# A two-layer sandwich block on 8 cores: six token tiles' attention product kept in DRAM and their residual rebuilt later, the low-rank product on four row groups

**Profiler page.** How to read it: one execution, slowest core, us unless ns; L and a number is a source line. 1 busy time by engine, 2 the same in 40 slices (tenths; PEclk the granted TensorE clock), 3 DMA queues, 4 the chain that set the end, 5 groups by cost and what they waited for, 6 DMA issues and landing times.

```text
span 1050.0 us, 22850 instructions; the slowest of 8 cores (1042.3 to 1050.0 us)
## 1 busy us (share of the span) xinstructions
PE 976.0 (93%) x9168; PEld 864.9 (82%) x9168; DVE 462.4 (44%) x793; ACT 323.0 (31%) x932; POOL 87.2 (8%) x164
## 2 busy tenths in 40 slices
PE   2569999999999999999997889999999999999994
PEld 1458888887888888888986778888888888888884
DVE  6986666686666677765765520000000000003444
ACT  4961111111111111112755542222222222225554
POOL 0021000000000000000010002011111110010010
PEclk9659999999999999999998999999999999999997
DMA  8999999999999999998999955954433445557899
GB/s 274 326 272 254 257 249 240 245 250 251 264 252 231 229 247 260 255 260 219 305 233 288 276 106 79 166 82 81 64 64 68 67 67 81 83 86 254 296 314 335
DMA packets 40505, 216.03 MB, mean 206 GB/s; under 512 B 5184, under 2 KB 5712, under 8 KB 22736
## 3 DMA queue, kind: packets, MB, share of 16 engines
q0 software_dynamic: 21392, 82.36, 44.5%
q1 hardware_dynamic: 16704, 117.51, 33.8%
q10 hardware_dynamic: 2304, 14.69, 3.4%
HBM read 250.76 MB, written 31.46 MB: 269 GB/s over the span
## 4 chain that ended last, share of the span: by engine, by line
PE 79%; DMA 12%; DVE 3%; issue 3%; ACT 1%; DVEq 0%; SPq 0%; ACTq 0%
PE pm L327 76%; DMA stage<-mw 5%; DMA xmid<-stage 4%; DMA stage<-x 3%; DMA mo<-x 1%; PE pm L387 1%; DVE bnst L465 1%; DVE psj L489 1%; PE pt L313 1%; ACT fm L782 0%; PE pk L364 0%; PE pk L321 0%; ACT wr L853 0%; DVE fm L616 0%; DVEq L904 0%
## 5 line engine op out<-in xcount | busy, mean ns | idle before, releaser
L327 PE MATMUL pm<-wr,fm 128*128 128x256 bf16 x7936 | 890.7, 274 | 1.9 <-DVE wr L503 1.2
L327 PEld LDWEIGHTS pm<-wr,fm 128*128 128x128 bf16 x7936 | 773.7, 98 | 94.8 <-issue 3.2
L789 ACT ACTIVATE junk<-mo 128x256 bf16<-128x256 bf16 x128 | 53.3, 416 | 354.7 <-DVE mo L509 354.3
L489 DVE TENSOR_REDUCE psj<-stage 128x64 bf16<-128x2048 int32 x64 | 145.9, 2281 | 6.2 <-DMA stage<-mw 5.7
L595 DVE TENSOR_REDUCE st<-acc 128x2 f32<-128x32 f32 x8 | 1.5, 182 | 319.5 <-ACT junk L816 319.5
L810 ACT ACTIVATE mo<-pm 128x256 bf16<-128x256 f32 x128 | 49.1, 383 | 268.5 <-PE pm L387 268.5
L509 DVE SCALAR_TENSOR_TENSOR mo<-pm,mo 128x256 bf16<-128x256 f32 x128 | 53.9, 423 | 111.0 <-PE pm L327 110.9
L503 DVE TENSOR_TENSOR wr<-wr,bm 128x1024 int32<-128x1024 int32 x64 | 78.4, 1225 | 8.0 <-DMA wr<-bw 1.0
L257 POOL DMA_DIRECT2D wr<-bw x64 | 34.6, 558 | 412.2 <-PE pm L327 314.3
L782 ACT COPY fm<-pt 128x1024 bf16<-128x1024 bf16 x64 | 62.2, 1012 | 21.3 <-PE pt L313 20.7
L257 POOL DMA_DIRECT2D wr<-bu x60 | 33.8, 577 | 390.7 <-PE pm L387 317.6
(11 more groups left out here) (69 smaller groups left out, 345.4 us busy)
## 6 DMA issues: line engine op xcount, KB each, us to landing
stage<-mw SPq DMA_DIRECT2D x64, 1024.0 KB, 14.0
wr<-bw POOLq DMA_DIRECT2D x64, 512.0 KB, 26.0
wr<-bu POOLq DMA_DIRECT2D x60, 512.0 KB, 12.9
mo<-x SPq DMA_DIRECT2D x16, 1024.0 KB, 15.9
stage<-x SPq DMA_DIRECT2D x16, 1024.0 KB, 13.9
xmid<-stage ACTq DMA_DIRECT2D x14, 1024.0 KB, 15.4
fm<-xmid POOLq DMA_DIRECT2D x8, 1024.0 KB, 14.6
y<-stage SPq DMA_DIRECT2D x7, 1024.0 KB, 9.7
```

What stands on the lines that cost most here:

```text
L327: ins = e.matmul(bank[:, 0:NS], fm[:, i * 4096 + k * 128:i * 4096 + (k + 1) * 128], slot(4 * t + c)[:, u * NS:(u + 1) * NS], start=(k == 0 ...
L489: e.tensor_reduce(out=psj[:, (q % 4) * 64:(q % 4 + 1) * 64], in_=mslot(q).rearrange("p (g w) -> p g w", w=32), axis=AX.X, op=ALU.add).then ...
L789: e.activation(junk[:, :], moblk(j, i), AF.Square, accum_out=accq(j, i)).then_inc(a_q, 1)
```

**Starting point.**

| | before |
|---|---|
| time, median of 3 runs | 1056.33 us (1056.0 to 1058.01) |
| the profiled execution: time | 1051.65 us |
| the profiled execution: span of its slowest core | 1050.0 us |
| TensorE (PE) busy, share of the span | 976.0 us, 93% |
| VectorE (DVE) / ScalarE (ACT) busy | 462.4 us / 323.0 us |
| mean granted TensorE clock, slowest core | 0.968 |
| chain that ended last: PE / DMA / all else | 79% / 12% / 9% |
| HBM read / written | 250.76 MB / 31.46 MB |

**Reference program.**

```python
def attn(data, mask, weight, bias):            # weight 4096 x 4096, zeroed in 32 x 32 blocks
    bm = mask.reshape(128, 32, 128, 32).sum(axis=(1, 3)) > 0
    w = (weight.reshape(128, 32, 128, 32) * bm[:, None, :, None]).reshape(4096, 4096)
    return einsum('bsk,nk->bsn', data, w) + bias

def ffn(x, W_up, gate_w, expert_bias, lora_A, lora_B):   # 4 experts, rank 8
    top1 = argmax(x @ gate_w.T + expert_bias, axis=-1)
    z = einsum('nh,erh->ner', x, lora_A)
    delta = einsum('ner,ehr->neh', z, lora_B)[top1]      # the chosen expert's alone
    return x @ W_up.T + delta

x = x + layernorm(attn(layernorm(x)))          # x is 8192 x 4096, float32
y = x + layernorm(ffn(layernorm(x)))
```

**Change tried.** Token tiles run in their natural order at the end. For the first six (TB = 6), the middle no longer stores the float32 sum: the bfloat16 product of attention is stored instead (`att`, in two pieces: column tiles 0 to 13, then 14 and 15) by ScalarE's queue. From the head of FFN column tile 3 on, x and `att` are loaded again in 24 pieces of 1024 columns, the sum is formed again on VectorE and stored to `xmid`. Tiles 6 and 7 are stored in the middle as before. From FFN block 24 on, the low-rank products of four blocks are issued together, ahead of the blocks' main product, each on 32 of the 128 rows; `zfm` and, from column tile 3 on, `bbj` hold their 32 rows four times, and eight PSUM banks are used in turn instead of four. `lora_B`'s slice is loaded ahead of W_up's. The wait of the third FFN column tile's weights for the residuals is gone, and column tile 15's weights are loaded late. The first x chunk comes in four pieces, and the second waits for them.

```diff
-TOK = [7, 0, 1, 2, 3, 4, 5, 6]
-LAST = [(j, TOK[k]) for j, k in
-        [(12, 0), (13, 0), (15, 0), (12, 1), (13, 1), (14, 0), (15, 1), (12, 2), (13, 2), (15, 2), (14, 1),
-         (12, 3), (13, 3), (14, 2), (15, 3), (14, 3)] + [(j, k) for k in range(4, 8) for j in (12, 13, 14, 15)]]
+TB = 6
+LAST = [(12, 0), (13, 0), (15, 0), (12, 1), (13, 1), (14, 0), (15, 1), (12, 2), (13, 2), (15, 2), (14, 1),
+        (12, 3), (13, 3), (14, 2), (15, 3), (14, 3)] + [(j, i) for i in range(4, 8) for j in (12, 13, 14, 15)]
...
+        d_am = [sem("d_am%d" % n) for n in range(TB)]
+        d_at = [sem("d_at%d" % n) for n in range(TB)]
+        d_rx = [sem("d_rx%d" % n) for n in range(4)]
+        d_ra = [sem("d_ra%d" % n) for n in range(4)]
+        d_rs = [sem("d_rs%d" % n) for n in range(4)]
+        v_rc = sem("v_rc")
...
+        banks8 = [pt[0][:, :].bitcast(F32), pt[1][:, :].bitcast(F32), pk[0][:, :], pk[1][:, :]] + [b[:, :] for b in pm]
+        fbank = lambda n: (pm[n % 4][:, 0:NS] if n < N4 else banks8[(n - N4) % 8][:, 0:NS])
...
+            def load_x0():
+                for u in range(4):
+                    e.dma_start(out=xin(0)[:, u * 1024:(u + 1) * 1024],
+                                in_=i_x[0:128, u * 1024:(u + 1) * 1024]).then_inc(d_x0[u], 16)
...
+                    if c == 1:
+                        e.wait_ge(d_x0[2 * h], 16)
+                        e.wait_ge(d_x0[2 * h + 1], 16)
...
-                        e.wait_ge(d_xm[s], 16 * (i // 2))
...
+            def load_back(p):
+                i, u = p // 4, p % 4
+                if i > 0:
+                    e.wait_ge(d_rs[u], 16 * i)
+                e.dma_start(out=rx(u), in_=i_x[i * 128:(i + 1) * 128, u * 1024:(u + 1) * 1024]).then_inc(d_rx[u], 16)
+                e.wait_ge(d_am[i], 16)
+                e.wait_ge(d_at[i], 16)
+                e.dma_start(out=ra(u), in_=d_att[i * 128:(i + 1) * 128, u * 1024:(u + 1) * 1024]).then_inc(d_ra[u], 16)
+
+            def store_xmid(p):
+                i, u = p // 4, p % 4
+                e.wait_ge(v_rc, p + 1)
+                e.dma_start(out=d_xmid[i * 128:(i + 1) * 128, u * 1024:(u + 1) * 1024], in_=rx(u)).then_inc(d_rs[u], 16)
+
+            e.wait_ge(v_n3, 2 * TC)
+            e.wait_ge(a_sq3, 2 * TC)
+            for s in range(4):
+                e.wait_ge(d_xm[s], 16)
+            e.wait_ge(t_mm, TILE_HEAD[JN + 3] + 1)
+            for p in range(4):
+                load_back(p)
+            for p in range(4 * TB):
+                store_xmid(p)
+                if 1 <= p and p + 3 < 4 * TB:
+                    load_back(p + 3)
...
-                        e.wait_ge(d_xm[0], 16 * 4)
-                        e.wait_ge(d_xm[1], 16 * 4)
-                        e.wait_ge(v_n3, 14)
-                        e.wait_ge(a_sq3, 14)
+                        for u in range(4):
+                            e.wait_ge(d_rs[u], 16 * TB)
...
+                elif b < 2:
+                    e.wait_ge(v_n3, 16)
+                    e.wait_ge(a_sq3, 16)
+                    e.wait_ge(d_xm[2 + b], 16)
+                    e.wait_ge(v_rc, 4 * TB)
                 else:
-                    e.wait_ge(t_mm, ROW_END[TOK[b - 2]] + 1)
-                    e.wait_ge(t_z, TC)
-                e.wait_ge(d_xm[(i % 2) * 2 + h], 16 * (i // 2 + 1))
+                    e.wait_ge(t_mm, ROW_END[b - 2] + 1)
+                    e.wait_ge(t_z, b - 1)
+                if i < TB:
+                    for u in range(2):
+                        e.wait_ge(d_rs[2 * h + u], 16 * (i + 1))
+                else:
+                    e.wait_ge(d_xm[(i % 2) * 2 + h], 16)
...
-                e.dma_start(out=bbj[0:32, b * NS:(b + 1) * NS],
-                            in_=i_bb[:, j * NS:(j + 1) * NS]).then_inc(d_bb[b], 16)
+                w = 32 if j < 3 else 128
+                e.dma_start(out=bbj[0:w, b * NS:(b + 1) * NS],
+                            in_=i_bb[0:w, j * NS:(j + 1) * NS]).then_inc(d_bb[b], 16)
...
-            for t in list(range(3, JN + 3)) + [2 * JN - 1] + list(range(JN + 3, 2 * JN - 1)):
-                if t == JN + 2:
-                    e.wait_ge(v_res, 11)
+            for t in list(range(3, 2 * JN - 3)) + [2 * JN - 1, 2 * JN - 3, 2 * JN - 2]:
+                if t == 2 * JN - 3:
+                    load_xmid(0)
+                    load_xmid(1)
+                if t - JN >= 3:
+                    load_bb(t - JN)
                 for c in range(4):
                     load_w(t, c)
-                if t - JN >= 3:
-                    load_bb(t - JN)
...
+            def lora4(n0):
+                for r in range(4):
+                    n = n0 + r
+                    j, i = FFN[n]
+                    if n < N4 + 4:
+                        if r < 2:
+                            e.wait_ge(a_tev, 8 * TC)
+                        else:
+                            e.wait_ge(v_zt, TC)
+                    else:
+                        e.wait_ge(a_ev, 2 * (n - 8 if n >= N4 + 8 else N4 - 4 + r) + 2)
+                    if POS[5, j, i] == TILE_HEAD[JN + j]:
+                        e.wait_ge(d_bb[bslot(j)], 16 if j == JN - 1 else 16 * (j // 3 + 1))
+                for r in range(4):
+                    j, i = FFN[n0 + r]
+                    e.matmul(fbank(n0 + r), zfm[32 * r:32 * r + 32, i * 128:(i + 1) * 128],
+                             bbj[32 * r:32 * r + 32, bslot(j) * NS:(bslot(j) + 1) * NS], start=True, stop=False)
+
+            def ffn_block(n):
+                j, i = FFN[n]
+                t = JN + j
+                if (n - N4) % 4 == 0:
+                    lora4(n)
+                for c in range(4):
+                    if POS[5, j, i] == TILE_HEAD[t]:
+                        if j == JN - 1:
+                            e.wait_ge(d_wl, 16 * 4)
+                        else:
+                            e.wait_ge(d_w[(4 * t + c) % RING], w_cnt(4 * t + c))
+                    for u in range(CK):
+                        k = c * CK + u
+                        ins = e.matmul(fbank(n), fm[:, i * 4096 + k * 128:i * 4096 + (k + 1) * 128],
+                                       slot(4 * t + c)[:, u * NS:(u + 1) * NS], start=False, stop=(k == KC - 1))
+                ins.then_inc(t_mm, 1)
...
+                if n < N4:
+                    ffn_early(j, i)
+                else:
+                    ffn_block(n)
...
+                e.tensor_copy(out=zpb[:, 32:128].rearrange("p (c r) -> p c r", r=32),
+                              in_=zpb[:, 0:32].unsqueeze(1).broadcast_to([128, 3, 32])).then_inc(v_gate, 1)
...
-                e.tensor_copy(out=zfm[0:32, i * 128:(i + 1) * 128],
-                              in_=pk[i % 2][:, :].bitcast(BF16)[0:32, 512:640]).then_inc(v_zt, 1)
+                e.tensor_copy(out=zfm[:, i * 128:(i + 1) * 128],
+                              in_=pk[i % 2][:, :].bitcast(BF16)[:, 512:640]).then_inc(v_zt, 1)
...
+            for i in range(TB):
+                for u in range(4):
+                    e.wait_ge(d_rx[u], 16 * (i + 1))
+                    e.wait_ge(d_ra[u], 16 * (i + 1))
+                    e.scalar_tensor_tensor(out=rx(u), in0=ra(u), scalar=s2(R, i, 1), in1=rx(u),
+                                           op0=ALU.mult, op1=ALU.add).then_inc(v_rc, 1)
...
+            def store_att(i, a, b, done):
+                e.dma_start(out=d_att[i * 128:(i + 1) * 128, a * NS:b * NS],
+                            in_=mo[:, i * 4096 + a * NS:i * 4096 + b * NS]).then_inc(done, 16)
...
+                if j == JA - 1 and i % 4 == 0:
+                    store_att(i // 4, 0, JA, d_am[i // 4])
+                if j == JN - 1 and i < TB:
+                    store_att(i, JA, JN, d_at[i])
...
-                if i < TC - 1:
+                if i >= TB:
                     e.dma_start(out=d_xmid[i * 128:(i + 1) * 128, h * HALF:(h + 1) * HALF],
                                 in_=xhalf(i, h)).then_inc(d_xm[n], 16)
+                else:
+                    e.wait_ge(d_at[i] if h else d_am[i], 16)
...
-                e.activation(out=moblk(j, i), in_=pm[s % 4][:, 0:NS], func=AF.Identity,
+                e.activation(out=moblk(j, i), in_=fbank(n), func=AF.Identity,
...
+                if i + 2 < TB:
+                    store_att(i + 2, 0, JA, d_am[i + 2])
```

More of the change, by code:

```diff
@@ L59 @@
 GATE = [8, 12, 15, 18, 21, 24, 27, 30]
+N4 = len(FIRST)
 ZT = [9, 13, 16, 19, 22, 25, 28, 31]
@@ L70, in build_program @@
     i_ag = nc.dram_tensor("agh", [128, 32 * 36], F32, kind="ExternalInput").ap()
-    i_bb = nc.dram_tensor("bb", [32, D], F32, kind="ExternalInput").ap()
+    i_bb = nc.dram_tensor("bb", [128, D], F32, kind="ExternalInput").ap()
     i_bias = nc.dram_tensor("bias", [1, D], F32, kind="ExternalInput").ap()
@@ L77, in build_program @@
     d_xmid = nc.dram_tensor("xmid", [T, D], F32, kind="Internal").ap()
+    d_att = nc.dram_tensor("att", [T, D], BF16, kind="Internal").ap()
     o_y = nc.dram_tensor("y", [T, D], F32, kind="ExternalOutput").ap()
@@ L108, in build_program @@
```

(95 more changed lines are left out.)

**Estimate beforehand.** TensorE was taken to bound the kernel nearly everywhere, except at the start, in the middle and in the last 14 us. The terms gave 1056.3 - 11 - 3 - 6 - 0.3 = 1036 us, range 1028 to 1045.

**Effect.** New time over old: 1.003, so close to no change.

The changed kernel takes 1061.4 us (median of 16 runs), the one before 1057.01 us beside it. The ratio is 1.003, with a 95% interval of 1.0017 to 1.0043: slower by 0.3%, where 2% faster was forecast. Every ratio here leaves out the few executions that took over 1.5% longer than the fastest of their kernel (3 of the 16 after, 2 of the 16 before), which is why it isn't the quotient of the two medians. The profiled execution took 1081.78 us and is one of those three; its core 2, with a span near the median time, is shown where no other is named.

What follows compares the result with a forecast made beforehand.

Steps and rivals of the forecast that it cites:

- The wait for residual buffers in the middle goes, worth 11 us and 3 us of clock: Middle, 500 to 620 us: taking the store out of the buffer turn saves 11 of 15 us idle, 3 of 5.4 clock.
- The new stores are early and from another buffer, and so cost little: Middle: half as many bytes stored, early, from another buffer; they can hold up ScalarE, so not all 15 us are counted.
- Low-rank products of four blocks side by side save 6 us: 104 blocks regrouped: 11.4 us become 26 groups of 0.19 us, 4.9 us; a saving of 6.5, counted as 6.
- The first chunk in pieces gains 0.3 us: Start: pieces let VectorE begin earlier, but what follows arrives no earlier; a gain of 0.3 us.
- The rebuild falls where the DMA engines have room: Rebuilding the sum falls where DMA engines have room; no term in the forecast sum.
- strongest way to the other side: Rebuilt sums delay column tile 15's weights or first finished tiles, row groups run serially: 1060 us; slower by over 0.2%: 0.03.

**Why the forecast failed.**

The main cause first. The change frees the middle of the kernel and loses the gain at the end of a later piece of work that it adds. The sum x + attention is formed again for six token tiles (31 MB of extra DMA traffic), and the last store of that must land before column tile 15's weights can be loaded into the same SBUF; these stand in GpSimd's queue ahead of the weights that TensorE needs next. In the profiled execution the rebuild's sums ran from about 673 us to 869 to 911 us, depending on the core. TensorE needed the weights behind it at 905 to 913 us, and a slice of weights took some 20 us to land. Blocks 208 to 256, of the 256 of both products, took 185.2 us on the median core and 210.0 on the slowest, against 171.2 with no wait; in an ordinary execution of 1061.14 us it was 182.8 and 190.7. Without the rebuild the kernel took 1043.65 us in place of 1061.4, which is 18 of the 25 us between the forecast and the result. With four tiles of six rebuilt, on engines just as full but with the last sum at 798 to 827 us, it took 1046.24, and blocks 208 to 256 took 171.2 us on every core. The time is that of the slowest of eight cores, so it follows the core whose rebuild ended last: the slowest core now ends 15.6 to 26.9 us after the fastest, where it was 7.4 to 10.3.

Step by step:

- **The wait for residual buffers in the middle goes, worth 11 us and 3 us of clock.** Right in size: the 24 blocks of the middle took 103.1 us in place of 118.4, 15.3 us less, and the granted clock was 0.97 to 1.00 in the two windows where it had been 0.97 and 0.94. From one load of x to the next into the same buffer it is 28 to 31 us from token tile 2 on (cores 2 and 4), where it was 28 to 43 (cores 0 and 2); the forecast had this turn fall from 34 us, a store and a load, to 18, which stand in no row. That the DMA engines stay near saturation there was wrong: their share fell from 0.96 and 0.92 to 0.71 and 0.75 (core 2). The store's part isn't shown by itself, since no run took it out without the rest of the change.
- **The new stores are early and from another buffer, and so cost little.** Wrong, by 6.9 us on the median core. The stores of token tiles 0 and 1 begin while attention's last mask and weight slices are being loaded, on engines already at a share of 0.88 to 1.02. These slices came late, and five blocks took 24.4 us in place of 17.5 (on core 2 5.4 us of it are TensorE's wait, and the clock was at 0.83 from 480 to 500 us). With the two tiles' stores left out, on the kernel without the rebuild, they took 17.5 again, and the time fell from 1043.65 to 1039.06 us, inside the range of the forecast. The forecast had looked for the price on ScalarE, in the middle, and not for what the DMA engines were doing at the moment when the stores start.
- **Low-rank products of four blocks side by side save 6 us.** Right in kind, half the size: 3.0 us over 104 blocks. Put alone into the kernel before, they gave a ratio of 0.9964 (0.9952 to 0.9976). Four products were taken as 0.19 us; they take 0.22, and the matmul behind them starts 0.11 us later than in a plain row of them (128 matmuls of 0.1091 us are 13.97 us, and the first 128 behind the four take 14.08), 0.33 together; 26 groups at 0.14 us more than counted are 3.6 us, which brings the 6.5 us worked out down to 2.9. The Trainium skill says (TensorEngine Tiling (Array Packing), Key Properties) that changing the tiling mode drains the engine; the trace agrees in that the 0.11 us appear at each return to all rows, though no run here takes the mode change alone.
- **The first chunk in pieces gains 0.3 us.** Wrong in sign. VectorE's first statistics start at 7.1 us in place of 9.7 (medians of the cores), but the second chunk is asked for only once the first has landed; its statistics start at 17.0 in place of 15.9 us and the third's at 24.5 in place of 22.9. The first attention block came at 75.9 us in place of 74.1; with the first chunk loaded as before it came at 74.3.
- **The rebuild falls where the DMA engines have room.** The step that failed, and it carried the result. The room was real (a share of 0.46), but it was not compared with the size of what goes in. In the kernel before, 700 to 800 us, the weights took 0.46 of the engines; 31 MB more in the 240 us to the deadline are 130 GB/s on the other half. At the rate of the uncast transfers near the end of the kernel (335 GB/s with 0.99 of the engines) that is 0.39 of the engines, and would have fitted. But in the same window the queue of the rebuild moved 144 GB/s with 0.48 of the engines on core 2 and 108 with 0.43 on core 4, or 302 and 253 for a full share, so that 130 GB/s take 0.43 to 0.52 of the 0.54 left. The total share was 0.93 to 1.03 on core 2 from 640 to 900 us, with no margin. No end of the rebuild was worked out, and what stood behind it in the queue was not looked for. Why some cores move less than others is open. The forecast named the delay of column tile 15's weights as its strongest way to the other side, at 1060 us, and gave 3 in 100 to a slower kernel. That 1060 is so near to 1061.4 is luck in part: it had the four low-rank products run one after another as well, and they didn't.
- **The end.** The forecast put the new order of the token tiles at nothing. From the start of the last matmul on, the median core took 15.9 us in place of 14.4, and 15.3 to 16.4 in the experiments that keep this order; that the first token tile to finish no longer has its sum in SBUF may be why, and isn't shown.

The pieces, for the median core: +1.8 (start), +1.3 (blocks 0 to 112), +6.9, -0.3, -15.3, -1.5, +12.5, +1.5 make +6.9 us (the third and the last but one are the stores' and the rebuild's). The time measured over 16 runs is 4.4 us longer; the two profiled executions exaggerate it, a quick one of the kernel before (1051.65 us) and a long one of the changed (1081.78 us).

Loading column tile 13 ahead of tile 15, with all work kept, took 1055.1 us, a ratio to the kernel before of 0.9992 (0.9959 to 1.0024) that overlaps the changed kernel's. The loss in blocks 208 to 256 was 7.7 us on the median core and 9.7 on the slowest, against 11.6 and 19.5 in the ordinary execution with the old order, and the span of the median core fell from 1051.3 to 1045.7 us over all executions. The queue's order is thus a part of the cause and not all of it: two column tiles' weights and two loads of the sum are still asked for within 14 us at the end of the rebuild. What was not tried is a rebuild that ends earlier with all six tiles, by starting sooner, moving fewer bytes or having more buffers.

**What to carry to other kernels.**

Work moved into idle time has an end, and something waits for it: work out that end from the bytes and the share of the engines that is left, at the pace of the slowest core, and compare it with the moment when its buffers are needed. Look also at what stands behind the waiting transfer in the same queue; a load that must wait for a buffer belongs behind those that need nothing. And price a new transfer in the stage where it starts, by the DMA share of that window, not by the stage that it is meant to relieve.

**What the runs showed of the hardware.**

The GB/s of a profile count a load that casts float32 to bfloat16 by the bytes that it writes. In the kernel before, GpSimd's queue is given 82.36 MB, which is 128 slices of weights at 0.52 MB, 14.7 MB of the stored sum and some small ones, while the 250.76 MB read from HBM come out only with 1.05 MB a slice. So 76 GB/s at a share of 0.46 and 335 GB/s at 0.99 are nearly the same rate. Counted by the bytes read, a full share stood for 327 GB/s with weights alone (core 0 before, 700 to 800 us), 329 with masks and weights (240 to 440 us), and 338 with the loads of the sum and the stores of y (core 2 after, 1000 to 1040 us).

Transfers in smaller pieces beside the weights came out dearer. The rebuild's queue moved 253 to 302 GB/s for a full share (cores 4 and 2 after, 700 to 800 us). Its rows are 2 and 4 KB where those of the loads of the sum are 8 KB; whether that or the mix is the reason, no run shows. A full share says that there is no room; how much of it an added transfer takes is best read from a transfer of the same size in the same company. The landing of a weight slice grew with the rebuild, from a median of 12.9 us (core 0 before) to 21.8 us (core 4 after). The Trainium skill says (DMA: Bandwidth & Descriptors, Queues, rings and completion order) that each engine goes round robin between the queues that have work; the longer landings beside the rebuild's queue agree with it, but no run here separates that from the engines' rate.

After TensorE had stood idle for 28.7 us on core 4, the granted clock was at 0.72 for the next 8 us and at 0.89 from 955 to 965 us. So a wait costs more than its length: in blocks 208 to 256 of this and the two other traces with the whole rebuild, 3.0 to 5.3 us more on every core that waited 6 us or longer.
